# A decoder's expert, channel and bias stages: masked experts summed in one bank, channel pairs by halves of partitions, folded value bias, another order

## The diff under test

- Experts. The chosen expert is known per token as a row of ones and zeros; a second row holds 0 for the chosen and -1e30 for the others. Both are transposed by a product with the identity (`cT`). Each hidden tile gets a second, bf16 product that adds -1e30 to the tokens of other experts, so that the relu gives zero there. The 16 second-layer products and the experts' bias then add up in one bank, and one VectorE step multiplies by the probability and adds the residual. Deciding the expert moves from `rt2` to `rt`.
- Channels. The q and k of a pair's two examples stand on the two halves of the partitions, in four products instead of two, and the chain behind works on 128 x 128 instead of 64 x 256. The stores to DRAM are six pieces instead of two.
- Biases. The values' bias times the output weights is added once to the output bias (`bo`), and the values' product has no bias product. The routing bias is added by VectorE.
- Layer norm. Epsilon is added by GpSimd ahead of the power, not by VectorE.
- Order. SKEW, HASTE, EARLY and some costs are other numbers.

```diff
@@ -61,15 +61,15 @@
 WINDOW, BUSY = 3.413, 0.37
 COUNTS = {"dots": 0.47, "apv": 1.5, "pv": 1.5, "tr": 0.9}
 
-SKEW = 13.2
-HASTE = [-18.2, -88.9, 83.5, -72.5, -147.3, -136.5, 190.6]
-EARLY = [[-6.7, 3.8, -19.7, 4.5, -28.3, 13.8, 25.9, -12.5],
-         [-228.9, 3.9, 10.2, -251.6, -52, 6.5, 107.2, 36.8],
-         [-62.3, 38.8, -2.7, -16.5, -1.5, 26.2, -50.1, 31.9],
-         [60.4, -6.9, -0.2, -21.6, -1.9, 41.6, -90.2, -104.8],
-         [-331.4, 39.5, 0.9, -134.7, -142.8, 98, 108.9, 180.9],
-         [-93.6, 82.2, -6, -314.3, -26, -20.7, 28.2, 196.1],
-         [-21.2, -5.6, 54.2, 44.2, 59.6, 62.3, 43.6, 55.2]]
+SKEW = 0
+HASTE = [-43.1, -179.4, 41.2, 31.9, 50.9, 39.5, 229.5]
+EARLY = [[-74, 34.7, -127.6, 44.3, 111.4, -21.7, 142.8, 108.3],
+         [-348.8, -103.7, 52.7, -752.3, 18.2, 132.2, 193.6, -320],
+         [2.6, 65.2, 106.3, 167, 276, 189.3, 78.4, 207.2],
+         [-192.1, -272.6, 66.3, 23.7, 53.9, 73.2, 74.1, -23.2],
+         [-117.9, -65.3, -121, -88.4, -67.5, 49.1, 3.3, 175.6],
+         [-160.3, 104.9, -2.8, -40.8, -23.8, -13.3, 204.9, 235.7],
+         [90.2, 9.9, 23.3, 56.3, 45.4, 47, 48.4, -152.1]]
 
 
...
@@ -130,6 +130,12 @@
     second = load("setup", "second", 0, 4.0, ("POOL", "L", "ln", OCT))
     experts = load("setup", "experts", 0, 9.0, ("POOL", "L", "ln", B - 1))
     scaled = {"L": [add("DVE", "setup", "mb", 1, 0.2)], "M": [add("DVE", "setup", "mb", 0, 0.2, second)], "X": []}
+
+    biased = {"X": []}
+    for i in range(2):
+        a = add("PE", "setup", "bo", i, 0.25, *([] if i else [second]), takes=[("T", ("setup", "bo", i))])
+        biased["L" if i else "M"] = [add("DVE", "setup", "bo", i, 0.2, a)]
+        until("T", ("setup", "bo", i), *biased["L" if i else "M"])
     context, masks = [], []
     for p in range(NP):
         context.append(load("R", "ctx", p, 3.0, second, *([("DVE", "R", "v", 2 * p - 4), ("DVE", "R", "v", 2 * p - 3)] if p > 1 else [])))
...
@@ -787,13 +794,18 @@
                             sp.wait_ge(*due)
                     for due in sigs["x_ready"].due(sp, ("L", "ln", OCT + 4), ("L", "ln", OCT + 5)):
                         sp.wait_ge(*due)
+
+                    for due in sigs["ksplit_ready"].due(sp, ("A", "ks", p)):
+                        sp.wait_ge(*due)
+                    for j in range(2):
+                        sp.dma_start(k.rearrange("s c (j x) -> j c s x", j=2)[j], kpart[C * j:C * j + C]).then_inc(split_stored, 16)
                     for due in sigs["qsplit_ready"].due(sp, ("A", "qs", p)):
                         sp.wait_ge(*due)
-                    sp.dma_start(q.rearrange("s r f -> r s f"), qpart).then_inc(split_stored, 16)
-                    for due in sigs["ksplit_ready"].due(sp, ("A", "ks", p)):
-                        sp.wait_ge(*due)
-                    sp.dma_start(k.rearrange("s r f -> r s f"), kpart[0:C]).then_inc(split_stored, 16)
-                    passed[0] += 32
+                    for j in range(2):
+                        for m in range(2):
+                            sp.dma_start(q[:, C * m:C * m + C].rearrange("s c (j x) -> j c s x", j=2)[j],
+                                         qpart[C * j:C * j + C, :, S * m:S * m + S]).then_inc(split_stored, 16)
+                    passed[0] += 96
                     sp.wait_ge(split_stored, passed[0])
                     q = q.rearrange("s (r c) f -> r s (c f)", c=CR)
...
@@ -958,8 +971,11 @@
                     if s == "A":
                         last = mm(o[:, 0:D], lhsT=x[0:C], rhs=w("A_oT", C), start=True, stop=True)
                     else:
+                        if s != "X":
+                            for due in T.taken(pe, ("setup", "bo", int(s == "L"))):
+                                pe.wait_ge(*due)
                         mm(o[:, 0:D], lhsT=x, rhs=w(wnames[s][3]), start=True, stop=False)
-                        last = mm(o[:, 0:D], lhsT=w("ones"), rhs=w(wnames[s][5]), start=False, stop=True)
+                        last = mm(o[:, 0:D], lhsT=w("ones"), rhs=w(wnames[s][4]), start=False, stop=True)
                     last.then_inc(T.full_of(step), 1)
                 elif s == "R":
...
@@ -1017,7 +1033,11 @@
                             for j in range(2):
                                 last = mm(o[:, C * j:C * j + C], lhsT=x[:, j], rhs=w("A_vT"), start=True, stop=True)
                         else:
-                            last = mm(o[:, 0:2 * S], lhsT=w("A_qkT" if k == "qk0" else "A_kqT"), rhs=pairs(x), start=True, stop=True)
+
+                            for m in range(2):
+                                for j in range(2):
+                                    last = mm(o[C * j:C * j + C, S * m:S * m + S], lhsT=w("A_qkT")[:, C * m:C * m + C], rhs=x[:, j],
+                                              start=True, stop=True, skip_group_check=True)
                         last.then_inc(T.full_of(step), 1)
                     elif k == "dots":
...
@@ -1066,40 +1086,40 @@
                         for due in T.taken(pe, (s, "xT", 2 * i), (s, "xT", 2 * i + 1)):
                             pe.wait_ge(*due)
                         for j in range(2):
-                            mm(o[:, 12 * j:12 * j + 12], lhsT=xT[:, slot["XT", (s, i)], j], rhs=w("E_r"), start=True, stop=False)
-                            last = mm(o[:, 12 * j:12 * j + 12], lhsT=w("ones"), rhs=w("E_rb"), start=False, stop=True)
+                            last = mm(o[:, 12 * j:12 * j + 12], lhsT=xT[:, slot["XT", (s, i)], j], rhs=w("E_r"), start=True, stop=True)
                         last.then_inc(T.full_of(step), 1)
                     elif k == "cT":
-                        for due in sigs["combine_ready"].due(pe, (s, "rt2", i)):
+                        for due in sigs["chosen_ready"].due(pe, (s, "rt", i)):
                             pe.wait_ge(*due)
                         for due in sigs["x_ready"].due(pe, ("L", "ln", B - 1)):
                             pe.wait_ge(*due)
                         for j in range(2):
-                            last = pe.transpose(o[0:NE, S * j:S * j + S], combine[:, i % 2, j, :], ident)
+                            for kind in range(2):
+                                last = mm(o[32 * kind:32 * kind + NE, S * j:S * j + S], lhsT=chosen[:, i % 2, j, kind, :], rhs=ident,
+                                          start=True, stop=True, skip_group_check=True)
                         last.then_inc(T.full_of(step), 1)
                     elif k == "h":
                         p, f = i // NF, i % NF
                         pe.wait_ge(loaded4, 16)
                         for due in T.taken(pe, (s, "xT", 2 * p), (s, "xT", 2 * p + 1)):
                             pe.wait_ge(*due)
-                        mm(o[:, 0:2 * S], lhsT=ew1[:, S * f:S * f + S], rhs=pairs(xT[:, slot["XT", (s, p)]]), start=True, stop=True) \
-                            .then_inc(T.full_of(step), 1)
-                    elif k == "b2":
-                        p = i // 2
                         for due in T.taken(pe, (s, "cT", p)):
                             pe.wait_ge(*due)
-                        mm(o[:, 0:D], lhsT=combineT[0:NE, p % 2, S * (i % 2):S * (i % 2) + S], rhs=w("E_b2", NE),
-                           start=True, stop=True).then_inc(T.full_of(step), 1)
+                        mm(o[:, 0:2 * S], lhsT=ew1[:, S * f:S * f + S], rhs=pairs(xT[:, slot["XT", (s, p)]]),
+                           start=True, stop=False, skip_group_check=True)
+
+                        e = f // 2
+                        mm(o[:, 0:2 * S], lhsT=byexpert[:, e, :], rhs=othersT[:, p % 2, :],
+                           start=False, stop=True, skip_group_check=True).then_inc(T.full_of(step), 1)
                     else:
                         p = i // 2
                         for due in T.taken(pe, *[(s, "h", NF * p + f) for f in range(NF)]):
                             pe.wait_ge(*due)
-                        for e in range(NE):
-                            for b in range(2):
-                                f = 2 * e + b
-                                last = mm(o[:, D * e:D * e + D], lhsT=HID[:, f, S * (i % 2):S * (i % 2) + S],
-                                          rhs=ew2[:, D * f:D * f + D], start=b == 0, stop=b == 1)
-                        last.then_inc(W.full_of(step), 1)
+                        mm(o[:, 0:D], lhsT=chosenT[:, p % 2, S * (i % 2):S * (i % 2) + S], rhs=w("E_b2"), start=True, stop=False)
+                        for f in range(NF):
+                            last = mm(o[:, 0:D], lhsT=HID[:, f, S * (i % 2):S * (i % 2) + S],
+                                      rhs=ew2[:, D * f:D * f + D], start=False, stop=f == NF - 1)
+                        last.then_inc(T.full_of(step), 1)
             loads2 = []
             for step in steps["PE"]:
...
@@ -1202,7 +1222,8 @@
                     A(lexp, ldiff, ACT.Exp).then_inc(sigs["lexp_ready"].next(step), 1)
                     return
                 elif k == "cT":
```

(179 more changed lines are left out.)

100 lines of the change are left out of this document (51 added, 49 removed).

## The computation

```python
x = ln(x + disentangled_attention(x))      # L: 16 heads of 8, content and position terms, biases
x = ln(x + retention(x, ctx))              # R: decay matrix
x = ln(x + fp4_ffn(x))                     # F: both operands quantised in blocks of 16
x = ln(x + channel_attention(x))           # A: 64 heads of ONE channel, causal
x = ln(x + window_attention(ctx, ctx, x))  # X: 16 heads
# M and E:
x1 = ln(x + mha(x)) * g1 + b1              # M: 16 heads of 8, biases
gp, ep = softmax(x1 @ w_group + b_group), softmax(x1 @ w_expert + b_expert)
e = one best of 8 experts                  # best group of 4, then best of its 2
y = gp[g] * ep[e] * (relu(x1 @ w1[e] + b1[e]) @ w2[e] + b2[e])    # hidden width 256
x = ln(x + (ln(x1 + y) * g2 + b2n))        # E
```

## Baseline

| what | value |
|---|---|
| time, median of 3 | 1069.78 us |
| the profiled execution's time | 1066.9 us |
| its span | 1065.1 us |
| mean granted TensorE clock | 0.941 |
| TensorE busy | 938.6 us (88%) |
| VectorE busy | 731.9 us (69%) |
| ScalarE busy | 671.4 us (63%) |
| GpSimd busy | 226.6 us (21%) |
| chain that ended last | TensorE 61%, ScalarE 18%, VectorE 14%, issue 4% |

### Profiler output for the unedited kernel

The page is one execution under the profiler, slowest core; times in us unless marked ns, Lnnn a source line. Parts: engine busy times, 40 slices in busy tenths (PEclk is TensorE's granted clock), DMA queues, the critical chain, the costliest instruction groups (busy, mean ns, idle before and its releaser), DMA issues.

```text
span 1065.1 us, 22467 instructions
## 1 busy us (share of the span) xinstructions
PE 938.6 (88%) x8641; PEld 647.1 (61%) x8641; DVE 731.9 (69%) x1783; ACT 671.4 (63%) x1749; POOL 226.6 (21%) x352
## 2 busy tenths in 40 slices
PE   6998889997887795998999889899889998789995
PEld 5995669975555453554554545575565555456784
DVE  6766666676788959675388597388775567536686
ACT  4557785567342462587777878838568668966532
POOL 0000110000335104432123211343133102040322
PEclk9999999999798677899899999999999989999998
DMA  3000000002000101012000100001001000000000
GB/s 98 2 2 1 2 1 1 2 2 74 16 11 11 34 2 34 25 36 94 7 1 2 40 6 2 2 23 43 14 18 25 1 2 6 1 1 1 6 11 11
DMA packets 15545, 17.79 MB, mean 17 GB/s; under 512 B 1424, under 2 KB 14352, under 8 KB 14608
## 3 DMA queue, kind: packets, MB, share of 16 engines
q1 hardware_dynamic: 15440, 16.36, 5.3%
HBM read 12.94 MB, written 3.41 MB: 15 GB/s over the span
## 4 chain that ended last, share of the span: by engine, by line
PE 61%; ACT 18%; DVE 14%; issue 4%; DMA 1%; SPq 1%; POOL 1%; ACTq 0%; POOLq 0%; DVEq 0%
PE ps_W L895 11%; ACT scores L1168 10%; PE ps_W L1100 6%; PE ps_PA L1055 5%; PE ps_W L912 5%; PE ps_T L929 5%; PE ps_T L1085 4%; PE ps_T L938 3%; PE ps_W L1032 3%; DVE least L1430 3%; ACT weightsT L1176 2%; PE ps_W L1039 2%; ACT scores L1197 2%; PE ps_T L867 2%; PE ps_W L909 2%
## 5 line engine op out<-in xcount | busy, mean ns | idle before, releaser
L1238 POOL TENSOR_TENSOR statistics<-statistics,minus_half 128x1 f32<-128x1 f32 x128 | 74.0, 579 | 767.7 <-DVE statistics L1330 767.2
L1197 ACT ACTIVATE scores<-ps_W 128x1024 f32<-128x1024 f32 x128 | 128.7, 1029 | 58.0 <-PE ps_W L1039 57.2
L1168 ACT ACTIVATE scores<-ps_W,least 128x128 f32<-128x128 f32 x512 | 140.9, 388 | 14.9 <-DVE least L1430 13.2
L929 PE MATMUL ps_T<-weights,scores 128*128 128x128 f32 x768 | 116.2, 288 | 24.1 <-ACT weightsT L1176 14.5
L1176 ACT COPY weightsT<-ps_T 128x512 f32<-128x512 f32 x192 | 106.0, 591 | 37.2 <-PE ps_T L929 33.0
L1395 DVE TENSOR_TENSOR k_by_head<-kT,weights 128x512 f32<-128x512 f32 x96 | 65.3, 692 | 82.9 <-PE ps_W L912 49.1
L929 PEld LDWEIGHTS ps_T<-weights,scores 128*128 128x128 f32 x768 | 88.2, 146 | 54.7 <-ACT weightsT L1176 23.5
L912 PE MATMUL ps_W<-k_by_head,qT 64*128 64x512 f32 x384 | 113.6, 663 | 3.7 <-ACTq L1173 3.6
L1157 ACT COPY positions<-ps_W 128x1024 f32<-128x1024 f32 x64 | 64.8, 1012 | 52.6 <-PE ps_W L895 52.6
L1168 ACT ACTIVATE scores<-scores,least 128x128 f32<-128x128 f32 x256 | 80.3, 394 | 16.2 <-DVE least L1430 16.0
L1430 DVE TENSOR_REDUCE least<-ps_W 128x8 f32<-128x1024 f32 x64 | 77.7, 1218 | 14.3 <-PE ps_W L912 13.1
(11 more groups left out here) (214 smaller groups left out, 1769.0 us busy)
## 6 DMA issues: line engine op xcount, KB each, us to landing
positions<-q_rows SPq DMA_DIRECT2D x72, 32.0 KB
positions<-in_experts SPq DMA_DIRECT2D x1, 2048.0 KB, 9.0
q_rows<-positions SPq DMA_DIRECT2D x8, 192.0 KB, 2.1
positions<-k_rows SPq DMA_DIRECT2D x48, 32.0 KB
positions<-in_weights SPq DMA_DIRECT2D x1, 1399.0 KB, 5.8
x<-in_x SPq DMA_DIRECT2D x8, 128.0 KB, 4.7
positions<-in_mask SPq DMA_DIRECT2D x8, 128.0 KB, 3.3
positions<-in_ctx SPq DMA_DIRECT2D x8, 128.0 KB, 2.1
```

The source lines that it names most:

```text
L929: last = pe.transpose(o[:, S * n:S * n + S], Sb[:, slot["S", (s, i)], c:c + S], ident)
L1168: ins = A(Sb[:, n, S * x:S * x + S], src[:, S * x:S * x + S], ACT.Exp, scale=-1.0, bias=least[:, n, x:x + 1])
L1197: A(Sb[:, slot["S", (s, i)]], W.tile(step)[:], ACT.Exp).then_inc(W.free_of(step), 1)
```

## A guess before measuring

TensorE, busy 88% of the span, was taken to bound the kernel. VectorE's relief and the new order were to bring -20 us, less TensorE's 0 to +5 us, giving 1050 us, range 1026 to 1076.

## On the chip

The kernel now needs 2.0% more time.

The changed kernel takes 1090.07 us (median of 4 runs, 1086.49 to 1090.92) against 1069.3 us before: a ratio of 1.0202, interval 1.0155 to 1.0249. It is slower, and outside the range that was given.

A forecast was written before the change was run, and what follows sets the result against it.

The forecast's parts named there:

- TensorE's work: All of TensorE: added mask products nearly cancel the dropped bias products and cheaper channel product, net 0 to +5 us.
- 20 for the mask products: Experts' hidden layer on TensorE: 128 bf16 products of 256 columns at about 0.16 us each, 20 us in all.
- 15 for what is dropped: TensorE: values' and routing bias products, some 19 us recorded, counted about 12; quartered channel product saves perhaps 3 us.
- VectorE's relief: Combination, epsilon steps, scans and channel chain: VectorE loses some 85 us of 732, little of it on the path.
- 10 us of TensorE's idle time: Where VectorE runs beside TensorE at 80%: 10 us of TensorE's 126 us idle time come back.
- 8 us of clock: In those same slices, a fuller TensorE is granted a higher clock, bringing 8 us.
- 2 us in the final chain: End of kernel: eight steps (2.8 us) become one of 0.35; GpSimd adds about half a microsecond twice; 2 us gained.
- The new order: Order of work over the whole kernel: may pack another few microseconds.
- The named way to the other side: Hidden layer waits for routing, transpose and copy; eight pairs lose about 2 us each, about 1088 us; slower overall: 0.24.

## Afterwards

### Why the prediction was wrong

The prediction took 20 us off for a VectorE with less to do and priced the new order at nothing. The main cause of the loss, as far as the runs show it, is the order of work: the changed kernel came with one that its plan, computed when the program is built, holds better and the chip does not. The kernel before took 65 to 69 us more than its plan of 999.9 us, the changed one 100 us more than its plan of 989.6. With nothing but the order constants replaced, by others planned at 1001.9 us, the old code took 1098.9 us instead of 1064.5 (ratio 1.0327, 1.0293 to 1.0361). The new code took 1090.1 us in the order that came with it, and 1090.9 and 1074.4 us in two others found by the same search. So the order alone moves either code by 16 us and more, as much as most of the loss. That the new parts have no share in it is not shown: the best of their orders still is 1.2% slower than the kernel before (1.0062 to 1.0178).

**TensorE's work: about right, with its terms mis-sized.** The prediction put the net at 0 to +5 us, 20 for the mask products less 15 for what is dropped. Taken as busy time times granted clock, the work fell by 7.4 us (893.7 to 886.4); but that sum moves by 7 to 11 us when only the order of one code changes (886.7 to 893.7 in the old one, 881.3 to 892.5 in the new), so what is shown is that it did not grow. One mask product starts the next product 0.11 us later, and leaving all 128 out took 14.4 us of this work and 15 us of time away (1074.8 us): with the same caution, the rest of the change saved about 22 us where 15 had been counted. The mask is paid for in full, and the other parts save more than it costs.

**VectorE's relief: right in size, wrong in what it brings. This step failed.** Some 85 us were to go, 79.7 us went (731.9 to 652.3). This was to give back 10 us of TensorE's idle time, 8 us of clock and 2 us in the final chain. Only the last came: from TensorE's last product to the end it is 8.5 us instead of 12.1. Idle time as a whole rose by 18.8 us (126.4 to 145.3), and the lower clock added 12.6 us more (44.9 to 57.5). That VectorE was 81% busy beside a TensorE with gaps was read as a VectorE that holds TensorE up. A busy share does not say that. Waits of 1.2 us and over on TensorE grew from 44.2 to 73.9 us while VectorE had less to do. Each engine takes its tasks in a fixed sequence, and that alone can make a long wait: a product of stage R waited 5.99 us for a VectorE step of 0.28 us, because 6.5 us of quantisation (317.71 to 324.23 us) stood ahead of that step in VectorE's queue.

**The new order: passed over in half a sentence.** That it "may pack another few microseconds" took the order for a detail, without a term in the sum. The planned span fell from 999.9 to 989.6 us, and the measured one rose by 24.0. The planner counts lower clock too little: it charges the old kernel 22.0 us and the new one 12.6, a gain of 9.4; one profiled execution of each shows 44.9 and 57.5, a loss of 12.6. The size of that loss is uncertain: the old order with its tasks shifted by up to 0.1 us, as fast as before in its median (1066.8 us), shows 59.5 us in its profiled execution, the slowest of ten. In the order that costs the old code 34 us it is 77.6 us, and the granted clock was 0.911 to 0.921 in all four executions, against 0.938 to 0.946 in the seven of the kernel before beside them. What the planner misses shows in the traces: with the new code in the old order TensorE was busy for 22.00 of 22 us at a granted clock of 0.50, the level of 1.2 GHz, mostly on the channel stage's products. The products of 512 columns among them took 1062 ns each there and 629 ns on average in the kernel before. In another stretch, of the old code in its found order, it was busy for 19.23 of 20 us, 12.2 of them on the same products, at 1.00. The Trainium skill ("TensorE: Matmul & The Clock Gate", Part 1: The HAM clock gate) describes a gate with a full and a half rate that follows how busy the array has been. The two levels agree with these rows. The busy time of the profile alone did not tell which of them was granted, since it was nearly the same at both. Why some orders hold the clock down beside these products is not shown.

**The named way to the other side was not the one.** It had the hidden layer wait for the routing, at some 1088 us: nearly the measured time, so the agreement is luck. TensorE waited 1.5 us in all ahead of the hidden products, and not at all ahead of the transposes of the routing rows. Shortening two other new waits in the same order, for epsilon and for the stores of the channel rows, left the time at 1090.9 us.

**What stays open.** Whether the new code has an order as good as the old kernel's is not known: in the five that were tried it took 90 to 103 us more than planned and was idle on TensorE for 133.6 to 145.3 us, against 124.6 to 130.9 in the three orders made for the old code. One new part can be behind that and was tried in one order only, the channel rows' way through DRAM in six stores instead of two: in the best order found for the new code TensorE waited 19.2 us for these rows, against 9.1 in the kernel before, as much as the 10 us that this order is behind. The new code in the old order took 1106.6 us and the old code in the new one 1115.9, so an order does not carry over to the other code. One order was found for the old code, not many; how exceptional its own order is, is known only from that one and from the slightly shifted copy. Which of the long waits of the new order cost most was not tried one by one.

### What to carry to other kernels

When a change brings a new static order with it, that is a second change, and here it was the larger: time the old code in a second order of equal plan before crediting or blaming the new code, and the new code in more than one. Split the span into work at full clock, what lower clock adds, and idle time, to see which of them grew; here the order alone moved the first by 7 to 11 us and the second by over 30, so small differences in one execution say little. A busy engine beside a waiting one is not yet its cause; look for the wait that ends last, and for where in its queue the releasing task stands.

### What the runs showed of the hardware

- TensorE can be without a gap for 14 to 22 us and still be granted half its clock (13.93 us of 14, and 22.00 of 22, at 0.50), in stretches where the channel stage's products prevail (contractions over 9 and 32 rows in bf16, and float32 products of 512 columns with 32 weight columns). They do not settle it alone: a stretch with 19.23 us of 20 busy, 12.2 of them on the same products, was granted 1.00.
- A bf16 product of 256 columns that adds to the bank of a float32 product has a record of 273 ns but delays the next product by only 0.11 us, and 128 of them left out took 14.4 us of full-clock work away: records of pipelined products are no prices.
- Four products per pair into halves of the result's partitions, of 128 columns each, were recorded with 6.2 us over all pairs, the two of 256 columns that they replace with 10.0 us.
